# Two AdaLN-FFN blocks on one core: block 0 feature-major in batches of four heads, block 1 in groups of 1024 tokens with gate and up in seven products

## The chip, the cores and the metric

The kernel runs on one core of a Trainium2 chip. The metric is the device time of one execution in microseconds. Before the change the median of three runs is 1396.68 us (1396.57 to 1396.88). Engines are named as the profile names them: PE (TensorE), PEld (its weight loads), DVE (VectorE), ACT (ScalarE), POOL (GpSimd), SP (SyncE, here only an issuer of transfers).

## The reference, cut to what matters

The input x has 128 batches, 32 heads (tokens) and 512 features, in float32. Block 0 makes a long convolution along the 512 positions with one kernel per head, then a linear layer with a mixture of eight rank-16 experts. Block 1 makes a linear layer with one of 32 rank-16 adapters per batch, then a gated feed-forward with 1792 hidden units.

```python
# block 0, per head; u is x with positions past the batch's length set to 0
K = 2 * Re(einsum('hn,hnl->hl', Cs, exp(dtA * l)))        # kernel of each head
y = causal_conv(u, K) + u * D                             # masked again
x1 = x + y @ W_base.T + b_base + 2 * sum_e w_e (y @ A_e.T) @ B_e.T
# w: softmax over 8 experts, less a sigmoid threshold, clipped at 0, normalised

# block 1, on 4096 tokens; adapter a of the token's batch
z = x1 @ base_weight.T + base_bias + (x1 @ A_a.T) @ B_a.T
d = silu(z @ (gate_w * (gate_su @ gate_sv)).T) * (z @ (up_w * (up_su @ up_sv)).T)
out = x1 + d @ (down_w * (down_su @ down_sv)).T
```

## The kernel before

Every float32 product is split: an operand is the sum of a high part (fp32r) and a low part (the rest), and three matmuls make high x high, high x low and low x high. `split3` (L1144) issues these for a list of tiles. The high part is a copy on ACT (`high`, L614), the low part a subtraction on DVE (`low`, L804), so the page shows most of ACT's and DVE's work under L615 and L806, and most of PE's under L1149. The engines run separate programs and wait for each other by semaphores; each program is in order.

**Beginning.** DVE, POOL and ACT compute the exponents, phases, sines and decays from which the 32 kernels are made (L837 to L906). ACT waits for the scale rows (`s_scl`, four transfers into `down_w`, L388) before it loads `up_w` and makes the sines. POOL makes the low parts of the scale rows in nine pieces (`low_scales`, L561), some before and some after its part in the decays. PE makes the kernels in 16 rows (L1163 to L1170); they go to memory with zeros in front (`k_d`), and a transfer with a step of one element reads each back as a Toeplitz tile (`load_toep`, L411).

**Block 0** runs one turn per head (`turn` in every engine's program, in the order of `phase_a`, L327). In PE's turn h (L1182): LoRA and gates of head h (`ps_s`), the first half of its base product (`ps_b`), the mixture of head h-1, a scale tile, four transposes of y of head h+1 (`ps_ty`), the second half of the base product, a scale tile, the convolution of head h+2 (`ps_y`; the input `ut_r` is stationary, the Toeplitz tile moves), and the transpose of the weighted LoRA rows. DVE masks y, makes low parts, the gating chain on 8 experts (L975 to L1002), x1 with batches in the partitions (L1011) and the product of a scale tile with 448 or 512 columns of a weight (L953). gate_w, up_w and down_w stay in SBUF. x1 goes to memory.

**Block 1** runs 8 groups of 512 tokens (`group`, L1351). The head of a group, in two units of 256 tokens (`unit_in`, `unit_h`, `unit_z`), transposes x1 (`xt`) and the gathered adapter rows (`a_raw`) on PE and makes z. Then for each of 14 hidden chunks, 24 matmuls of 512 columns for gate and up and 12 for down into four output banks that stay open over the group; the split of the next weight chunk, SiLU, the product and its split run beside it. Gate, up and down chunks are split anew in each group.

Of the kernel before, what the change touches and what calls it, by code (L numbers as in the profile page):

```python
# [8 lines left out]
I32 = mybir.dt.int32  # L22
# [11 lines left out]
AGW = EXPERTS * RANK0 + EXPERTS + 2  # L34
# [4 lines left out]
GW = HID // KD  # L39

SC_MOV = (0, HID, 2 * HID)
SC_STAT = (2 * HID + DIM, 2 * HID + 2 * DIM, 2 * HID + 3 * DIM)
SC_ALL = 3 * HID + 3 * DIM
GT = 512
NG = BATCH * SEQ // GT
UT = 256
LA, LC = 16, 32

PH_S, PH_C, PH_Q, NPH = 0, LA + 2, 2 * LA + 2, 2 * LA + 2 + LC
NDEC = LA + LC  # L50
HQ = 16

# [10 lines left out]
H_BANK = ((3, 0), (1, 2))  # L63
Z_BANK = (((3, 1), (0, 2)), ((2, 2), (3, 2)))


def wait(eng, sem, value):

    if isinstance(value, int) and value <= 0:
        return  # L70
    eng.wait_ge(sem, value)


def build(nc, t):

    ctx = ExitStack()
    with ctx:
# [3 lines left out]
        def sb(name, shape, dt=F32, scope=ctx):  # L81
            return scope.enter_context(nc.sbuf_tensor(name, shape, dt))

        def ps(name, shape, scope):
            return scope.enter_context(nc.psum_tensor(name, shape, F32))


        gate_w = sb("gate_w", [P, KD, HID])
        up_w = sb("up_w", [P, KD, HID])
        down_w = sb("down_w", [P, CH, DIM])  # L90
        wstage = sb("wstage", [P, KD, DIM])
        ident = sb("ident", [P, P])
        bias1 = sb("bias1", [P, KD])
        blockmask = sb("blockmask", [P, UT])
        idx_i = sb("idx_i", [P, 2 * NG], I32)
        idx_f = sb("idx_f", [P, 2 * NG])
        idx_u = sb("idx_u", [P, 2 * NG], U32)
        rowid = sb("rowid", [P, 1])
        a_raw = sb("a_raw", [P, DIM])
        b_raw = sb("b_raw", [P, DIM])  # L100


        sa = ExitStack()
        base_r = sb("base_r", [P, 2, KD, DIM], F32R, sa)
        ag_raw = sb("ag_raw", [P, KD, AGW], F32, sa)
        ag_r = sb("ag_r", [P, KD, 2, AGW], F32R, sa)
        moeb_raw = sb("moeb_raw", [P, DIM], F32, sa)
        moeb_r = sb("moeb_r", [P, 2, DIM], F32R, sa)
        mask = sb("mask", [P, DIM], F32, sa)
        bias0 = sb("bias0", [P, DIM], F32, sa)  # L110
        len_i = sb("len_i", [P, 1], I32, sa)
        len_f = sb("len_f", [P, 1], F32, sa)
        nbthr = sb("nbthr", [P, 2], F32, sa)
        xa = sb("xa", [P, 2, KD, P], F32, sa)
        ut_r = sb("ut_r", [P, 2, 2, KD, P], F32R, sa)
        small = sb("small", [P, 2, 64], F32, sa)
        hw = sb("hw", [P, P], F32, sa)
        hwt_r = sb("hwt_r", [P, 2, 2, P], F32R, sa)
        ag_sum = sb("ag_sum", [P, AGW], F32, sa)
        scales_r = sb("scales_r", [P, SC_ALL], F32R, sa)  # L120

        s4 = ExitStack()
        pack = sb("pack", [P, 6, SEQ], F32, s4)
        mult = sb("mult", [P, NPH], F32, s4)
        offs = sb("offs", [P, 5], F32, s4)
        e_in = sb("e_in", [P, 2, SEQ], F32, s4)
        e_t = sb("e_t", [P, 2, SEQ], F32, s4)
        e_k = sb("e_k", [P, 2, SEQ], F32, s4)
        e_r = sb("e_r", [P, 2, SEQ], F32, s4)
        e_h = sb("e_h", [P, 2, SEQ], F32, s4)  # L130
        e_p = sb("e_p", [P, 2, SEQ], I32, s4)
        e_out = sb("e_out", [P, 2, SEQ], F32, s4)
        dpad = sb("dpad", [1, SEQ * LC], F32, s4)
        em1 = sb("em1", [P, SEQ], F32, s4)
        rho = sb("rho", [P, SEQ], F32, s4)
        theta = sb("theta", [P, SEQ], F32, s4)
        theta_h = sb("theta_h", [P, SEQ], F32R, s4)
        turns = sb("turns", [P, SEQ], F32, s4)
        theta_l = sb("theta_l", [P, SEQ], F32, s4)
        cw = sb("cw", [P, 18, SEQ], F32, s4)  # L140
        pfac = sb("pfac", [P, SEQ, LA], F32, s4)
        decay = sb("decay", [P, SEQ, NDEC], F32, s4)
        zeros = sb("zeros", [SEQ, 2, P], F32, s4)
        trig = sb("trig", [P, SEQ, NPH], F32, s4)
        GR, GI, INV2 = (cw[:, n, :] for n in (15, 16, 17))

        gate_flat = gate_w[:].rearrange("p k i -> p (k i)")
        ph_t, ph_h, ph_l = (gate_flat[:, n * SEQ * NPH:(n + 1) * SEQ * NPH].rearrange("p (h n) -> p h n", n=NPH)
                            for n in range(3))

        k_r = gate_flat[0:LA, 0:2 * SEQ * LC].rearrange("a (s h c) -> a s h c", s=2, c=LC).bitcast(F32R)

        scales_raw = down_w[:].rearrange("p c n -> p (c n)")[:, 0:SC_ALL]
        s4.close()
        toep = sb("toep", [P, 2, 2, DIM], F32R, sa)
        xr = sb("xr", [P, 2, DIM], F32, sa)
        ym = sb("ym", [P, DIM], F32, sa)
        yt_r = sb("yt_r", [P, 2, 2, KD, P], F32R, sa)
        x1t = sb("x1t", [P, 2, DIM], F32, sa)
        pa = ExitStack()  # L160
        ps_y = ps("ps_y", [P, DIM], pa)
        ps_ty = ps("ps_ty", [P, KD, P], pa)
# [135 lines left out]
        out_tok = out_d.rearrange("b h d -> (b h) d")  # L298

        def tile_ops(m, a, q):

# [1157 lines left out]
```

## Time and profile before

| | |
|---|---|
| profiled execution | 1396.25 us |
| its span, first to last instruction | 1394.4 us |
| median of three runs | 1396.68 us |
| PE busy | 1331.6 us (95%) |
| DVE busy | 747.3 us (54%) |
| ACT busy | 586.8 us (42%) |
| POOL busy | 122.6 us (9%) |
| moved by DMA | 90.92 MB, mean 65 GB/s |
| mean granted clock of PE | 0.990 |

A row of a timeline has the start, the duration, the engine, the source line, the operation, output <- inputs, the count of merged instructions, and in brackets the idle time before it and what ended it. Matmuls are pipelined, so a row's duration contains time in which the next row has begun; the distance from one start to the next is what a group of matmuls takes. 128*128 is the stationary tile, 128x512 the moving one.

### The profile page before, as it was taken

To read this page: it belongs to the slowest core of one execution; us is meant where nothing else is said; L and a number is where in the kernel's file an instruction comes from. 1 tells how busy PE (TensorE), PEld (TensorE's weight loads), DVE (VectorE), ACT (ScalarE), POOL (GpSimd) and SP (SyncE) were. 2 spreads that over 40 slices of the span, in tenths; PEclk is the share of its full clock that TensorE was granted. 3 is DMA by queue.
4 is the path that set the end of the run, shared out by engine and by line. 5 is a ranking of instruction groups with operands and counts; after the bars stand their busy time and mean duration, and the time that the engine had idled before them with its cause. 6 is when DMAs were issued, how large, how long until landed. Compare 5 with 4: busy or idle time off the path is not lost.

```text
span 1394.4 us, 20383 instructions
## 1 busy us (share of the span) xinstructions
PE 1331.6 (95%) x6866; PEld 1138.2 (82%) x6866; DVE 747.3 (54%) x1445; ACT 586.8 (42%) x1046; POOL 122.6 (9%) x95
## 2 busy tenths in 40 slices
PE   0689999999999999999999999999999999999999
PEld 0478888878888988888888889888988898889887
DVE  8779998885444434544344444444544354444433
ACT  1322333324554455444444553554455445443332
POOL 6531112121000000000000001000100010000000
PEclk9789999999999999999999999999999999999999
DMA  5347786742000300120012001200120020002000
GB/s 145 125 135 238 238 258 183 221 129 91 0 0 23 99 0 0 38 83 0 0 38 83 0 0 45 75 0 0 45 75 0 0 83 37 0 10 80 0 0 30
DMA packets 51012, 90.92 MB, mean 65 GB/s; under 512 B 5661, under 2 KB 13725, under 8 KB 50974
## 3 DMA queue, kind: packets, MB, share of 16 engines
q1 hardware_dynamic: 40094, 71.24, 15.8%
q10 hardware_dynamic: 8336, 11.01, 2.3%
q0 software_dynamic: 2560, 8.39, 2.0%
q8 instruction: 12, 0.20, 0.1%
q14 instruction: 10, 0.08, 0.0%
HBM read 73.65 MB, written 16.94 MB: 65 GB/s over the span
## 4 chain that ended last, share of the span: by engine, by line
PE 93%; DVE 4%; DMA 2%; ACT 1%; SPq 1%; issue 0%; ACTq 0%; DVEq 0%
PE bank L1149 53%; PE acc L1149 22%; PE ps_b L1149 7%; PE ps_y L1149 4%; PE ps_s L1196 2%; DMA down_w<-in_scales 1%; PE bank L1270 1%; PE ps_ty L1214 1%; PE ps_s L1198 1%; PE ps_w L1177 1%; PE bank L1253 1%; DVE small L988 0%; DVE ag_r L806 0%; DVE moeb_r L806 0%; PE ps_th L1233 0%
## 5 line engine op out<-in xcount | busy, mean ns | idle before, releaser
L1149 PE MATMUL acc<-down_r,act_r 128*128 128x512 f32 x1344 | 323.8, 390 | 0.0
L1149 PE MATMUL bank<-z_r,gate_r 128*128 128x512 f32 x1344 | 323.1, 389 | 0.5 <-DVE z_r L1066 0.5
L1149 PE MATMUL bank<-z_r,up_r 128*128 128x512 f32 x1344 | 322.9, 389 | 0.0
L1149 PEld LDWEIGHTS bank<-z_r,gate_r 128*128 128x128 f32 x1344 | 252.2, 188 | 53.1 <-DVE z_r L1066 0.9
L1149 PEld LDWEIGHTS bank<-z_r,up_r 128*128 128x128 f32 x1344 | 252.3, 188 | 52.4
L1149 PEld LDWEIGHTS acc<-down_r,act_r 128*128 128x128 f32 x1344 | 251.3, 188 | 51.8
L1081 DVE TENSOR_TENSOR act<-silu,bank 128x512 f32<-128x512 f32 x112 | 77.0, 688 | 364.4 <-PE bank L1149 351.9
L615 ACT ACTIVATE act_r<-act 128x512 fp32r<-128x512 f32 x112 | 70.9, 633 | 279.4 <-DVE act L1081 279.4
L760 ACT ACTIVATE silu<-bank 128x512 f32<-128x512 f32 x112 | 66.9, 597 | 135.9 <-PE bank L1149 135.5
L806 DVE TENSOR_TENSOR act_r<-act,act_r 128x512 fp32r<-128x512 f32 x112 | 77.5, 692 | 73.4 <-ACT act_r L615 73.4
L806 DVE TENSOR_TENSOR down_r<-down_w,down_r 128x512 fp32r<-128x512 f32 x112 | 77.4, 692 | 67.2 <-ACT down_r L615 66.5
L1149 PE MATMUL ps_b<-base_r,yt_r 128*128 128x512 f32 x384 | 104.7, 408 | 0.0
L1149 PE MATMUL bank<-xt_r,proj_r 128*128 128x256 f32 x768 | 103.1, 284 | 0.0
L1149 PEld LDWEIGHTS bank<-xt_r,proj_r 128*128 128x128 f32 x768 | 96.6, 192 | 0.0
L607 POOL DMA_INDIRECT a_raw<-in_lora_a,idx_u x16 | 15.3, 956 | 831.4 <-PE bank L1253 830.9
L615 ACT ACTIVATE down_r<-down_w 128x512 fp32r (+1 forms) x112 | 70.7, 631 | 24.6 <-PE acc L1149 24.1
L806 DVE TENSOR_TENSOR gate_r<-gate_w,gate_r 128x512 fp32r<-128x512 f32 x112 | 77.5, 692 | 0.0
L1149 PEld LDWEIGHTS ps_b<-base_r,yt_r 128*128 128x128 f32 x384 | 68.2, 191 | 11.3
L806 DVE TENSOR_TENSOR up_r<-up_w,up_r 128x512 fp32r<-128x512 f32 x112 | 76.7, 685 | 0.0
L615 ACT ACTIVATE gate_r<-gate_w 128x512 fp32r (+1 forms) x112 | 69.3, 618 | 0.0
L615 ACT ACTIVATE up_r<-up_w 128x512 fp32r (+1 forms) x112 | 69.2, 618 | 0.0
L1149 PEld LDWEIGHTS ps_y<-toep,ut_r 128*128 128x128 f32 x384 | 62.6, 193 | 6.7
(175 smaller groups left out, 1290.7 us busy)
## 6 DMA issues: line engine op xcount, KB each, us to landing
toep<-kernel_scratch SPq DMA_DIRECT2D x32, 512.0 KB, 5.4
xa<-in_x_t SPq DMA_DIRECT2D x32, 256.0 KB, 4.5
xr<-in_x SPq DMA_DIRECT2D x32, 256.0 KB, 2.9
x_scratch<-x1t SPq DMA_DIRECT2D x32, 256.0 KB, 3.1
res<-x_scratch SPq DMA_DIRECT2D x8, 1024.0 KB, 5.6
xt<-x_scratch SPq DMA_DIRECT2D x15, 512.0 KB, 3.8
out_x<-res SPq DMA_DIRECT2D x7, 1024.0 KB, 4.9
up_w<-in_up_wt ACTq DMA_DIRECT2D x1, 3584.0 KB, 11.2
```

The lines of the kernel that those rows point to most:

```text
L607: pool.indirect_dma_start(a_raw[:], None, t["lora_a"], row).then_inc(a_in, 16)
L615: return act.activation(out, in_, ACT.Copy)
L760: act.activation(silu[:], bank[2 * slot][:], ACT.Silu).then_inc(silu_done, 1)
L806: return dve.tensor_tensor(out, whole, high_.bitcast(F32), ALU.subtract)
L1081: dve.tensor_tensor(act32[:], silu[:], bank[2 * slot + 1][:], ALU.mult).then_inc(mul_done, 1)
L1149: last = pe.matmul(out, wk[a], xk[b], start=start and n == 0, stop=stop and n == total - 1)
L1177: pe.matmul(banks[a % 2][:, 0:width], lhs, rhs, start=True, stop=True).then_inc(s_wfull, 1)
L1196: pe.matmul(ps_s[:, 0:2 * AGW], yt[j][0], ag_r[:, j].rearrange("p s n -> p (s n)"), start=j == 0, stop=False)
L1198: last = pe.matmul(ps_s[:, 0:AGW], yt[j][1], ag_r[:, j, 0], start=False, stop=j == KD - 1)
L1214: last = pe.transpose(ps_ty[:, j, :], ym[:, j * P:(j + 1) * P], ident[:])
L1253: last = pe.transpose(bank[2][:, k * P:(k + 1) * P], a_raw[:, k * P:(k + 1) * P], ident[:])
L1270: last = pe.transpose(bank[j][:, kk * UT + tt * P:kk * UT + (tt + 1) * P], xt[:, tt, k * P:(k + 1) * P], ident[:])
```

## The change

The whole program is written anew; there are no loops in it any more, all heads, groups and pairs stand in a row. What differs in the work:

- **Layout.** Heads are handled in 8 batches of four (`HB = 4`). The convolution has the Toeplitz tile stationary and the input moving, so y comes with features in the partitions and is not transposed. y of four heads lies interleaved in `yt_r` (head innermost): a head's slice has a step of four elements. The base product and the mixture have features in the partitions too and run over four heads at once, 512 columns. x1 is made with features in the partitions, from xa, and stored so.
- **PE's slot s** of block 0: convolution of head s, mixture s-6, LoRA and gates of head s-1, once in four slots the transposes of the weighted LoRA rows, scale tiles, base product s-4. DVE does the gating chain once for four heads. The scale tiles of gate and up fall in 14 slots, those of down in 7.
- **Weights.** DVE multiplies the scales into gate and up in SBUF; POOL makes four combinations of their 128-row blocks (`comb`); plain blocks and combinations are stored to `ws_d`, down to `wd_d`, and block 1 loads them again in rounds of seven tiles.
- **Scales.** One transfer of 128 rows in place of four of 4; the high and low parts are made with four DVE operations instead of POOL's pieces. All of gate and up is loaded at the beginning, on ACT's queue, in 14 transfers; ACT waits for base_raw, ag_raw and moeb_raw before the sines.
- **Block 1** runs 4 groups of 1024 tokens. gate and up of a pair of hidden chunks and two halves of the tokens are a 2x2 product of blocks, made in seven products in place of eight, with sums on DVE and combinations of z made at the head of the group. The hidden values of the group stay in SBUF; then down runs over 28 (half, chunk) steps. Adapter A rows are gathered without a transpose, eight gathers per 256 tokens.

The core of the diff, ordered by engine (PE, DVE, ACT); lines that the parts above do not speak of are left out:

```diff
-            def group(g, last):
-                gate_up(g, 0)
-                gate_up(g, 1)
-                down(g, 0)
...
+            for s in range(SEQ):
+                conv(s)
+                if s >= 6:
+                    mixture(s - 6)
+                if s >= 1:
+                    lora_and_gates(s - 1)
+                if s >= HB and s % HB == 1:
+                    transpose_h(s // HB - 1)
...
+                if s >= HB:
+                    base(s - HB)
...
+            def lora_and_gates(h):
...
+                for k in range(KD):
+                    pe.matmul(ps_ag[:, 0:2 * AGW], yt_r[b % 2][:, 0, k, :, j], ag_r[:, k].rearrange("p s n -> p (s n)"),
+                              start=k == 0, stop=False)
...
+            def unit_stage(g):
+                lora_h(g, 0)
+                lora_h(g, 1)
+                project(g, 0, 0)
+                project(g, 0, 1)
+                lora_out(g, 0, 0)
+                lora_h(g, 2)
+                lora_h(g, 3)
...
+            def products(g, p):
+                n = PAIRS * g + p
+                for j in range(PRODS):
+                    pe.wait_ge(w_split, TILES * g + PRODS * p + j + 1)
...
+                    elif j == 4:
+                        pe.wait_ge(s1_made, n + 1)
+                    elif j == 5:
+                        pe.wait_ge(u3_made, n + 1)
...
+                        pe.wait_ge(c22_made, n + 1)
+                    for m in range(2):
+                        split3(PROD_BANK[j][:, m],
+                               [[w_r[:, j, part, 2 * P * m + P * k:2 * P * m + P * (k + 1)] for part in range(2)]
+                                for k in range(2)],
+                               [[z_r[g % 2][:, j, part, k] for part in range(2)] for k in range(2)],
+                               start=j < 4, more=j >= 4).then_inc(prod_done, 1)
...
+            for g in range(NG):
+                unit_stage(g)
+                for p in range(PAIRS):
+                    products(g, p)
+                down(g)
...
+            def pair(g, p):
...
+                w_low(q + 6)
+                w_low(q + 7)
+                dve.wait_ge(prod_done, 14 * n + 6)
+                dve.wait_ge(s1_made, n + 1)
+                wait(dve, mul_done, 4 * n)
+                dve.tensor_tensor(u2[:], s1[:], BB[:], ALU.add).then_inc(u2_made, 1)
+                w_low(q + 8)
...
+                dve.wait_ge(prod_done, 14 * n + 8)
+                dve.wait_ge(u2_made, n + 1)
+                dve.tensor_tensor(u3[:], u2[:], BC[:], ALU.add).then_inc(u3_made, 1)
+                dve.wait_ge(u3_made, n + 1)
+                dve.tensor_tensor(u3[:], u3[:], BD[:], ALU.add).then_inc(c22_made, 1)
+                w_low(q + 9)
+                dve.wait_ge(prod_done, 14 * n + 10)
+                multiply(g, p, 0, 2, g11[:], BA[:, 1])
...
+            def at_high(g, u):
+                if g:
+                    act.wait_ge(a_in, 128 * (UNITS * g + u + 1))
...
+                else:
+                    act.wait_ge(a_in, 128 * UNITS)
...
+                if s in (24, 26, 28, 30):
+                    at_high(0, (s - 24) // 2)
```

## Rows read from the trace of the kernel before

**Rows 1.** The page, part 1: busy time, share of the span, instructions of PE.

```profile
PE 1331.6 (95%) x6866; PEld 1138.2 (82%) x6866; DVE 747.3 (54%) x1445; ACT 586.8 (42%) x1046; POOL 122.6 (9%) x95
```

**Rows 2.** Windows: stretch, length, busy (x) PE PEld DVE ACT POOL, PEclk, DMA share, GB/s.

```profile
0.00:101.17 101.17, 47.28 (x280) 39.65 (x281) 81.28 (x140) 25.57 (x41) 54.78 (x34) 0.87 0.41 130
101.17:294.00 192.83, 192.83 (x1119) 169.62 (x1118) 176.65 (x496) 58.32 (x188) 34.86 (x27) 1.00 0.70 220
...
336.45:471.46 135.01, 134.55 (x675) 114.39 (x673) 57.44 (x94) 66.72 (x106) 3.78 (x4) 1.00 0.04 12
```

**Rows 3.** Timeline of PE in a group: start, duration, of up and down twelves.

```profile
353.57 2.88 PE L1149 MATMUL bank<-z_r,up_r 128*128 128x512 f32 x12
356.29 2.88 PE L1149 MATMUL acc<-down_r,act_r 128*128 128x512 f32 x12
```

**Rows 4.** Timeline of PE in the head of the second group.

```profile
454.67 1.60 PE L1149 MATMUL bank<-xt_r,proj_r 128*128 128x256 f32 x12
456.11 0.52 PE L1149 MATMUL bank<-hm_r,bg_r 128*128 128x256 f32 x3
456.47 1.60 PE L1149 MATMUL bank<-xt_r,at_r 128*128 128x256 f32 x12
```

**Rows 5.** Groups by line and form, DVE: count, busy us, mean ns of one.

```profile
L806 DVE TENSOR_TENSOR act_r<-act,act_r 128x512 fp32r<-128x512 f32 x112 | 77.5, 692 | 73.4 <-ACT act_r L615 73.4
...
L860 DVE TENSOR_TENSOR gate_w<-turns,mult 128x1056 f32<-128x1056 f32 x2 | 2.6, 1280 | 0.1
...
L889 DVE SCALAR_TENSOR_TENSOR cw<-trig 128x32 f32<-128x32 f32 x1 | 0.2, 205 | 0.0
...
L884 DVE SCALAR_TENSOR_TENSOR em<-e_p,em 128x32 f32<-128x32 f32 x1 | 0.2, 193 | 0.0
```

**Rows 6.** Timeline of PE in one turn of block 0.

```profile
132.09 0.37 PE L1196 MATMUL ps_s<-ag_r,yt_r 128*128 128x276 f32 x1
...
133.08 1.59 PE L1149 MATMUL ps_b<-base_r,yt_r 128*128 128x512 f32 x6
134.51 0.86 PE L1149 MATMUL ps_b<-moeb_r,hwt_r 128*128 128x512 f32 x3
135.21 0.37 PE L1177 MATMUL ps_w<-scales_r 128*128 x1
135.42 0.60 PE L1214 MATMUL ps_ty<-ident,ym 128*128 128x128 f32 x4
135.78 1.65 PE L1149 MATMUL ps_b<-base_r,yt_r 128*128 128x512 f32 x6
...
137.46 2.00 PE L1149 MATMUL ps_y<-toep,ut_r 128*128 128x512 f32 x12
139.31 0.29 PE L1233 MATMUL ps_th<-ident,hw 128*128 128x128 f32 x1
```

**Rows 7.** Timeline of POOL in block 1: a gather issued right behind another.

```profile
321.26 0.94 POOL L607 DMA_INDIRECT a_raw<-in_lora_a,idx_u  x1 [0.30 <-issue]
```

**Rows 8.** Timeline of ACT at the beginning: table load ahead of the sines.

```profile
29.74 1.28 ACT L633 ACT_TABLE_LOAD   x1 [29.74 <-DMA down_w<-in_scales]
```

**Rows 9.** Timeline of DVE at the beginning: one step on 32 elements.

```profile
41.08 3.96 DVE L896 TENSOR_TENSOR cw<-cw 128x32 f32<-128x32 f32 x1
```

**Rows 10.** Timeline of POOL at the same time.

```profile
40.96 4.03 POOL L569 TENSOR_TENSOR scales_r<-down_w,scales_r 32x1792 fp32r<-32x1792 f32 x1 [0.17 <-POOL zeros L578]
```

**Rows 11.** Timeline of PE at the beginning: kernels, and the first convolution.

```profile
48.30 1.88 PE L1165 MATMUL ps_y<-dpad,ident 1*16 1x512 f32 x2 [7.31 <-DVE pfac L906]
...
62.16 2.10 PE L1149 MATMUL ps_y<-toep,ut_r 128*128 128x512 f32 x12
```

**Rows 12.** DMA issues: count, KB each, median us from issue to landing.

```profile
out_x<-res SPq DMA_DIRECT2D x7, 1024.0 KB, 4.9
...
out_x<-res SPq DMA_DIRECT2D x4, 256.0 KB, 2.1
```

**Rows 13.** Timeline of PE at the end: the last down products.

```profile
1385.50 5.60 PE L1149 MATMUL acc<-down_r,act_r 128*128 128x512 f32 x24
```

More of the change, by code:

```diff
@@ L803, in _ @@
+            for g in range(NG):
+                unit_stage(g)
+                for p in range(PAIRS):
+                    pair(g, p)
+                down(g)
+        @block_.vector
         def _(dve):
@@ L1140, in _, with split3 @@
+            for g in range(NG):
+                unit_stage(g)
+                for p in range(PAIRS):
+                    pair(g, p)
+                down(g)
+        @block_.tensor
         def _(pe):
-            pe.sem_inc(down_done, 2)
-            pe.sem_inc(s_wmul, 2)
-            def split3(out, w, x, start=True, stop=True):
+            def split3(out, w, x, start=True, stop=True, more=False):
                 n, total = 0, len(w) * len(PASSES)
@@ new lines, in conv @@
+            def conv(h):
+                pe.wait_ge(ut_done, h + 1)
+                pe.wait_ge(toep_in[h % 2], 16 * (h // 2 + 1))
+                wait(pe, ym_done, h - 1)
+                if h < 2:
+                    pe.wait_ge(s_ks, 2)
+                for d in range(KD):
+                    last = split3(cv[h % 2][:, d * P:DIM],
+                                  [[toep[:, h % 2, part, d * P:(d + 1) * P] for part in range(2)]],
+                                  [[ut_r[:, h % 2, part, 0:DIM - d * P] for part in range(2)]],
+                                  start=d == 0, stop=d == KD - 1)
+                last.then_inc(conv_done, 1)
@@ new lines, in base @@
+            def base(n):
+                b, o = divmod(n, KD)
+                if n == 0:
+                    pe.wait_ge(s_wsp, 2)
+                if b == NB - 1 and o >= 2:
+                    pe.wait_ge(s_wmul, 2 * NGU + CH)
+                else:
+                    wait(pe, x1_done, n - 1)
+                split3(base_bank(n)[:], [[base_r[:, part, k, o * P:(o + 1) * P] for part in range(2)] for k in range(KD)],
+                       [[yt_r[b % 2][:, part, k].rearrange("p b h -> p (b h)") for part in range(2)]
+                        for k in range(KD)],
+                       stop=False).then_inc(base_done, 1)
@@ new lines, in mixture, with transpose_h @@
+            def mixture(n):
+                b, o = divmod(n, KD)
+                pe.wait_ge(hwt_done, b + 1)
+                split3(base_bank(n)[:], [[moeb_r[:, part, o * P:(o + 1) * P] for part in range(2)]],
+                       [[hwt_r[:, part] for part in range(2)]], start=False).then_inc(moe_done, 1)
+            def transpose_h(b):
+                pe.wait_ge(hw_done, b + 1)
+                wait(pe, hwt_done, b)
+                for j in range(HB):
+                    last = pe.transpose(ps_th[:].rearrange("p (b h) -> p b h", h=HB)[:, :, j], hw[:, j, :], ident[:])
+                last.then_inc(thw_done, 1)
@@ new lines, in lora_out @@
+            def lora_out(g, half, o):
+                for u in (2 * half, 2 * half + 1):
+                    pe.wait_ge(hm_split, UNITS * g + u + 1)
+                    pe.wait_ge(bg_split, UNITS * g + u + 1)
+                    last = split3(unit_cols(Z_BANK[half][o], u),
+                                  [[bg_r[:, u % 2, part, o * P:(o + 1) * P] for part in range(2)]],
+                                  [[hm_r[:, u % 2, part].rearrange("p (n b) -> p n b", n=NB) for part in range(2)]],
+                                  start=False, stop=u % 2 == 1)
+                last.then_inc(z_full, 1)
@@ L1390 @@
+            for g in range(NG):
+                unit_stage(g)
+                for p in range(PAIRS):
+                    products(g, p)
+                down(g)
 def kernel(**inputs):
```

1866 lines of the change are left out of this document (1001 added, 865 removed).

## The prediction

> **What bounds the kernel now.** The page comes first: PE is busy for 95% of the span [rows 1]. The windows by stage say where it is not [rows 2]: before 101.17 us, where the heads begin to run back to back, PE works 47.28 us, at a granted clock of 0.87, beside a VectorE that is busy for 81.28 us; after that PE is busy in all 192.83 us of the heads and in 134.55 of the 135.01 us of the first group of block 1, at a clock of 1.00. So two things count: the path through the other engines up to the first heads, and PE's own work after it. The durations of matmuls overlap, so that work is taken from the distances between starts in PE's timeline: 12 matmuls of 512 columns begin 2.72 us after the 12 before them, though each twelve lasts 2.88 us [rows 3]; 12 of 256 columns take 1.44 us and 3 of them 0.36 us [rows 4].
>
> **Part 1, gate and up.** Now 8 groups x 14 chunks x 24 matmuls of 512 columns, 2688 in all. After: 4 groups x 7 pairs x 7 products x 12, 2352. That is 28 twelves less, 28 x 2.72 = 76 us. Down keeps 4 x 28 x 12 = 1344. The products add combinations of weights, made by POOL in block 0 and written to memory, combinations of z at the head of each group, and sums of products. VectorE's work per pair, by its rows [rows 5]: 7 splits and 4 hidden products of 512 elements at 0.69 us, and 5 sums of 1024 elements at 1.28 us (the row has 1056), 14.0 us beside 7 x 2.72 = 19.04 us of PE. The order matters as well, as three products add onto a bank that holds an earlier one. Counted from the pair's start: products 2 and 3 end at 8.2 and 10.9 us; VectorE adds u2 until 9.4, splits a tile until 10.1, and adds u3 until 12.2, and product 5, which needs it, starts at 13.6. The sum that product 6 needs is there at 13.4 and wanted at 16.3; the last sum ends some 1.3 us after the pair and is wanted 2.7 us after it. I take no stall here. Below nothing it can't go, since PE's count is fixed; the other end is in the rivals.
>
> **Part 2, the head of a group.** Now x1 and the adapter rows are transposed on PE. After, per 1024 tokens: 4 lora_h of 12 x 256 columns, 8 project of 12 x 512, 8 lora_out of 6 x 256: 4 x 1.44 + 8 x 2.72 + 8 x 0.72 = 33.3 us. A group of 512 tokens now takes 135.0 us, of which 14 x 3 x 2.72 = 114.2 us are gate, up and down, so its head takes 20.8 us and two take 41.6: 8.3 us less per new group. After the last z, VectorE has 8 subtractions and 10 splits, in turn with ScalarE. By 0.69 us each and the waits between, the last split ends 9 us after PE is done with the head; the copy of product 0 waits for it and ends at 10 us (wanted at 10.9), and then u3 ends at 15 us where product 5 could start at 13.6. I take 1.4 us of stall per group and 3 us in the first, where weight splits lie between: 7 us. The bounds are 0 and 4 x 5 us.
>
> **Part 3, a head of block 0.** A turn now, from start to start [rows 6]: 0.99 us for LoRA and gates, 1.43 + 1.48 for the base product (before and behind a transpose), 0.70 mixture, 0.35 for four transposes of y, 0.2 for each of two scale tiles, 1.85 for the convolution, 7.27 us with what lies between. After, the four transposes go, since the convolution gives y with its features in the partitions; the others keep their counts and widths. From the start of convolution 4 to the end of convolution 31: 28 x 1.84 + 27 x 0.99 + 27 x 2.91 + 25 x 0.70 = 174, 11 slots with four 256-column scale products at 0.5 us and 6 with two of 512 at 0.42 us, 8, and 7 x 0.35 for transposing h, 2.5: 185 us. VectorE has four 512-element operations (2.8 us), the addition, 1.4 us of scaling in the slots that have it, and once in four slots the whole gating chain of some 4.2 us: 4.3 to 7 us in a slot of 6.5 to 7, where one slot may run over as the next is short.
>
> ScalarE has one wait that may show. at_high in slot 24 waits for all 32 gathers of adapter rows, and POOL starts those once the last plain weight block is stored, about 4 us after convolution 19. A gather is issued every 0.94 + 0.30 us [rows 7]: 40 us and some 3 to land, which is about 14 us after convolution 24. Behind it on ScalarE stand the splits of the next u and y, which convolution 26 needs at 11.5 us: 5 us of stall by this, with bounds of 0 and 12 us.
>
> Memory traffic grows by 12.8 MB of weight blocks and 7.3 MB for down. Slots 1 to 18 then move some 29 MB in 126 us, 233 GB/s; the heads now run at 220 GB/s with a DMA share of 0.70 [rows 2], which makes 314 at a full share, and each Toeplitz tile is asked for two convolutions ahead (13 us). Nothing is charged; at 200 GB/s it would be 20 us.
>
> **Part 4, up to the first heads.** The sines wait on ScalarE until 29.74 us for four small scale transfers to down_w [rows 8]; these become one transfer over all partitions. POOL's low scale parts go: VectorE's step of 32 elements at 41.08 us lasts 3.96 us [rows 9] while POOL is in such a piece, from 40.96 us for 4.03 us [rows 10]. Against that, the sines now wait for base_raw, fifth of the large loads on SP's queue, beside 7.3 MB on ScalarE's; I expect it at 27 us, 18 to 36 being possible. The kernels' products start at 48.30 and the first convolution at 62.16 us [rows 11]; I take 9 us off both, 53 us (50 to 62). Slots 0 to 3 are VectorE's: scales 6.4 us, indices 1.9, the weights' low parts 4, and 4.6 us of head work per slot, so convolution 4 starts at 75 us (70 to 92) where it now starts at 101.17 us [rows 2].
>
> **Part 5, between the blocks and the end.** After convolution 31 PE still has 5 base products, 7 mixtures, 2 LoRA steps and a transpose, 21.8 us. Then x1 of the last four features is made, split and used, a chain of VectorE and ScalarE of 1.6 us per feature that ends 4.5 us after PE's last mixture. At the end, the last tiles leave in one transfer of 1 MB, 4.9 us to landing, where four of 256 KB now need 2.1 [rows 12]; with 0.7 for the sum and 0.4 for the issue, 6 us after the last matmul, which now ends at 1391.1 us, 3.3 us before the span [rows 13].
>
> **The sum.** Convolution 4 at 75, convolution 31 ends at 75 + 185 + 5 = 265; x1 complete at 265 + 26.3 = 291; the head of group 0 ends 32 us later, 323. Then 28 x 19.04 + 112 x 2.72 + 3 x 33.3 + 7 = 945, so 1268; the end makes 1274. The profiled execution lies 1.85 us above its span (1396.25 and 1394.4) and the median of the runs 0.4 us above that: 1277 us.
>
> **A rule against it.** PE's stationary tiles for LoRA and gates are now read with a step of 4 fp32, as are the head slices on ScalarE and VectorE. The nearest rows are two VectorE operations of 32 elements [rows 5]: 205 ns where both inputs step by 66 elements, 193 ns where all are contiguous, so a step costs VectorE at most 0.4 ns per element, 0.2 us in a tile; no row shows PE. The Trainium skill (SBUF — State Buffer, Specifications (TRN2)) says that SBUF has lines of 16 bytes and needs two hits in a line for full bandwidth, and a step of 4 fp32 hits each line once. By the rule the sum would be that of rival A; by the VectorE rows it stays at 1277.
>
> **Rivals.** A, the stepped weight loads take twice as long: the eight loads of a head set the 0.99 us of its LoRA step, so 0.99 us more for each of 32 heads: 1277 + 32 = 1309. For it: these loads lie behind matmuls of 276 and 138 columns, too short to cover more; against it, the VectorE rows.
> B, sums and hidden products do not keep up in part: each of the 28 pairs loses 1.3 us where product 5 or 6 waits, 1277 + 36 = 1313. For it: u3 has only 1.4 us to spare; against it, 5 us in a pair in which VectorE has nothing to do.
> C, slower than before: the same place, but VectorE's work and waits for ScalarE last longer than PE's seven products. The time is 1277 + 28 x (L - 19.04), L being VectorE's time for a pair; it decides from L = 23.3 us, and with L = 24 us the kernel takes 1416. Against it: 14.0 us by rows; it would need the five wide sums, of which an input and the timing come from PSUM, at over 3 us each.
> D, the beginning is freer than I think: no stall for the gathers, convolution 4 at 70 us, no stall at the heads of groups: 1277 - 5 - 5 - 7 = 1260.
> That the change doesn't do what it says (fewer matmuls) is not open: the counts are in its loops.
>
> **Chances.** My forecast 0.62, with its own range 1265 to 1292; A 0.15, B 0.10, C 0.04, D 0.09. The range of 1262 to 1314 takes in A and B, leaves out C and the lower half of D, and holds the bounds of the stalls one at a time. A measurement of this kernel tells 0.2% from no change; all but C are far beyond it: faster 0.95, same 0.01, slower 0.04.
>
> **What would show it.** Right: starts of successive products 2.72 us apart through a pair; group heads of 33 to 35 us; slots of 6.5 to 7 us; a wait of some us on ScalarE for gathers near slot 24; the first convolution near 53 us. Wrong: PE idle before products 5 and 6 of every pair (B, C); a LoRA step of 2 us (A); the sines later than 35 us; PE idle inside the heads for toep.

## The result and the profile after

The changed kernel takes 1316.9 us (median of 4 runs, 1315.0 to 1318.3), the kernel before 1396.6: a ratio of 0.943, with a 95% interval of 0.941 to 0.945. The forecast was 1277 us with a range of 1262 to 1314, so the direction was right and the time 40 us too low, 3 us above the range.

Where the 40 us lie is seen when the span of the profiled execution (1316.0 us) is cut at the marks of the prediction. The views are the windows by stage; the columns are those of [rows 2].

```profile
0.00:85.73 85.73, 35.34 (x230) 30.63 (x230) 60.62 (x114) 23.80 (x26) 25.61 (x26) 0.93 0.64 210
85.73:301.23 215.50, 208.55 (x1035) 187.58 (x1036) 148.42 (x274) 75.21 (x108) 78.32 (x84) 0.96 0.68 217
301.23:363.75 62.52, 59.14 (x297) 50.63 (x297) 32.42 (x68) 23.45 (x49) 9.12 (x10) 0.97 0.33 114
363.75:608.50 244.75, 241.81 (x1106) 201.29 (x1105) 157.65 (x225) 107.54 (x184) 35.66 (x36) 1.00 0.37 122
```

Convolution 4 starts at 85.73 us (forecast 75); from there to the end of convolution 31 it takes 215.50 us (190, with the wait for gathers); from there to the first product of block 1 62.52 us (58). The fourth row is a whole group of block 1, 244.7 us where the prediction's terms make 33.3 + 7 x 19.04 + 28 x 2.72 + 1.4 = 244.1. All of block 1, from 363.75 to the last matmul at 1310.9, takes 947 us (945), and the end 5.1 us (6). So 10.7 + 25.5 + 4.5 + 2.2 - 0.9 = 42 us, the distance of the span from the 1274 us of the sum, and nearly all of it lies in block 0.

What PE waits for in the whole span, the four largest (engine, tile and line, releaser: us, times, longest):

```profile
PE ps_scale L1334 <- ACT trig L661: 43.2, 1, 43.2
PE ps_base L1327 <- DVE x1t L1043: 8.5, 2, 6.9
PE bank_c L1327 <- DVE u L1270: 6.4, 4, 1.7
PE ps_conv L1327 <- DVE ut_r L887: 2.9, 2, 2.7
```

Three things stand out: the sines release PE at 43.2 us, one wait of 6.9 us for the sum that forms x1, and four waits of at most 1.7 us in block 1. A fourth is in no list of waits, as PE is busy in it. This is a turn of block 0 in PE's timeline (start, duration; one LoRA step is four such pairs of matmuls):

```profile
133.72 0.92 PE L1327 MATMUL ps_base<-hwt_r,moeb_r 128*128 128x512 f32 x3
134.48 0.29 PE L1369 MATMUL ps_ag<-ag_r,yt_r 128*128 128x276 f32 x1
134.61 0.33 PE L1371 MATMUL ps_ag<-ag_r,yt_r 128*128 128x138 f32 x1
134.77 0.47 PE L1369 MATMUL ps_ag<-ag_r,yt_r 128*128 128x276 f32 x1
...
136.18 0.68 PE L1407 MATMUL ps_scale<-scales_r 128*128 128x256 f32 x4
136.70 2.91 PE L1327 MATMUL ps_base<-yt_r,base_r 128*128 128x512 f32 x12
```

The LoRA step runs from 134.48 to 136.18, 1.70 us, where [rows 6] have 0.99. The groups by line and form (count, busy us, mean ns) tell why, from 100 to 240 us for the weight loads and VectorE, from the whole span for ScalarE. The first line is the same load in the kernel before, from 100 to 300 us:

```profile
L1196 PEld LDWEIGHTS ps_s<-ag_r,yt_r 128*128 128x128 f32 x112 | 21.8, 194 | 0.0
```
```profile
L1369 PEld LDWEIGHTS ps_ag<-ag_r,yt_r 128*128 128x128 f32 x74 | 24.1, 325 | 0.9
...
L643 ACT ACTIVATE yt_r<-ym 128x512 fp32r<-128x512 f32 x32 | 36.4, 1137 | 127.7 <-DVE ym L1029 127.7
...
L887 DVE TENSOR_TENSOR yt_r<-ym,yt_r 128x512 fp32r<-128x512 f32 x19 | 21.4, 1126 | 9.2 <-ACT yt_r L643 9.2
L887 DVE TENSOR_TENSOR ut_r<-xa,ut_r 128x512 fp32r<-128x512 f32 x19 | 20.4, 1073 | 4.1 <-ACT ut_r L643 4.0
```

A weight load of y with its step of 4 fp32 lasts 325 ns; in the heads of the kernel before the same loads, contiguous, have a mean of 194. ScalarE's copy that writes y stepped lasts 1137 ns (599 before, where it reads PSUM), VectorE's stepped subtractions 1126 and 1073 (684 before, both).

ScalarE's timeline of the beginning (ACTq is an issue of a transfer):

```profile
15.44 5.88 ACTq L649 DMA_DIRECT2D up_w<-in_up_wt  x1
...
31.78 1.75 ACTq L649 DMA_DIRECT2D up_w<-in_up_wt  x1
33.56 1.28 ACT L643 ACT_TABLE_LOAD   x1 [33.56 <-issue]
34.85 2.98 ACT L643 ACTIVATE scales_h<-scales_raw 128x3328 fp32r<-128x3328 f32 x1
...
38.92 1.28 ACT L661 ACT_TABLE_LOAD   x1
```

ScalarE does nothing but issue its fourteen loads from 3.33 to 33.53 us, one of them for 5.88 us, and then makes three copies; the sines begin at 40.2 and end at 43.0. VectorE's arguments for them are complete at 29.9 us. In the kernel before ScalarE issues one transfer ahead of the sines:

```profile
29.28 0.44 ACTq L621 DMA_DIRECT2D up_w<-in_up_wt  x1
```

The wait of 6.9 us, by the timelines of POOL, ScalarE and PE:

```profile
208.21 1.12 POOL L602 DMA_INDIRECT a_first<-in_lora_a,ia_u  x1 [5.50 <-DMA gate_up_scratch<-up_w]
...
249.61 0.94 POOL L602 DMA_INDIRECT a_first<-in_lora_a,ia_u  x1 [0.30 <-issue]
...
252.49 0.63 ACT L643 ACTIVATE at_r<-a_first 128x512 fp32r<-128x512 f32 x1 [9.28 <-DMA a_first<-in_lora_a,ia_u]
...
256.54 5.49 PE L1327 MATMUL ps_base<-yt_r,base_r 128*128 128x512 f32 x12 [6.95 <-DVE x1t L1043]
```

POOL issues the 32 gathers in 42 us, at the spacing of [rows 7]; ScalarE stands 9.28 us before the first split, VectorE behind it, and PE 6.95 us before a base product, as VectorE makes the sum that frees its bank only after the split. That product then lasts 5.49 us where the others last 2.92: PE, which had stood idle, runs it at the lower of its two clocks, 1.2 GHz in place of 2.4. The window of this product has a granted clock of 0.50 (the columns of [rows 2]):

```profile
256.54:262.03 5.49, 5.49 (x13) 4.32 (x14) 4.12 (x6) 2.06 (x4) 0.00 (x0) 0.50 0.86 239
```

In block 1 the same views show what the prediction had counted. A pair of group 0 in PE's timeline, the first pair of group 1, and the third sums in VectorE's:

```profile
386.32 2.88 PE L1327 MATMUL bank_a<-z_r,w_r 128*128 128x512 f32 x12
389.04 2.88 PE L1327 MATMUL bank_d<-z_r,w_r 128*128 128x512 f32 x12
...
625.45 2.97 PE L1327 MATMUL bank_c<-z_r,w_r 128*128 128x512 f32 x12 [1.57 <-DVE u L1270]
...
397.40 1.22 DVE L1270 TENSOR_TENSOR u<-u,bank_c 128x1024 f32<-128x1024 f32 x1 [0.90 <-PE bank_c L1327]
398.65 1.22 DVE L1272 TENSOR_TENSOR u<-u,bank_d 128x1024 f32<-128x1024 f32 x1
```

Products start 2.72 us apart. The third sum ends at 398.62 us, 1.3 us before the product that needs it (399.92); only in a group's first pair does PE wait, 1.57 us in this one. In a steady pair of 19.04 us VectorE is busy 12.8 us and idle 6.2.

### The profile page after: what moved, and what is told of

It reads as the page before. It is cut to its first block, busy times and chain, and to the rows that moved or that the text cites. A ratio compares the mean times of both kernels' runs of the same rounds, so it can differ in the third digit from the quotient of the medians.

```text
span 1316.0 us, 15711 instructions
## 1 busy us (share of the span) xinstructions
PE 1242.5 (94%) x5832; PEld 1050.7 (80%) x5832; DVE 849.5 (65%) x1308; ACT 528.4 (40%) x875; POOL 219.7 (17%) x221
## 4 chain that ended last, share of the span: by engine, by line
PE 86%; DVE 5%; POOL 2%; ACTq 2%; ACT 2%; issue 2%; DMA 1%; SPq 0%; POOLq 0%; DVEq 0%
PE bank_c L1327 20%; PE bank_a L1327 19%; PE bank_d L1327 19%; PE bank_b L1327 13%; PE ps_base L1327 6%; PE ps_conv L1327 3%; POOL a_first L602 2%; ACTq L649 2%; PE ps_ag L1369 2%; PE ps_ag L1371 1%; DVE w_r L887 0%; DVE z_r L887 0%; PE ps_scale L1407 0%; PE ps_scale L1327 0%; DVE u L1270 0%
## 5 line engine op out<-in xcount | busy, mean ns | idle before, releaser
L887 DVE TENSOR_TENSOR w_r<-raw,w_r 128x512 fp32r<-128x512 f32 x308 | 208.0, 686 | 36.5 <-ACT w_r L643 36.5
L643 ACT ACTIVATE w_r<-raw 128x512 fp32r<-128x512 f32 x308 | 183.6, 620 | 67.3 <-PE bank_b L1327 50.1
L602 POOL DMA_INDIRECT low_raw<-in_lora_a,ia_u x96 | 99.7, 1039 | 607.2 <-DVE at_r L887 510.9
L1327 PE MATMUL bank_c<-z_r,w_r 128*128 128x512 f32 x672 | 161.9, 390 | 6.4 <-DVE u L1270 6.4
L1327 PE MATMUL bank_a<-z_r,w_r 128*128 128x512 f32 x672 | 161.6, 389 | 1.2 <-ACT s L836 1.2
L1327 PE MATMUL bank_d<-z_r,w_r 128*128 128x512 f32 x672 | 161.4, 389 | 0.0
L1327 PEld LDWEIGHTS bank_c<-z_r,w_r 128*128 128x128 f32 x672 | 125.8, 188 | 34.0 <-issue 8.0
L1327 PEld LDWEIGHTS bank_a<-z_r,w_r 128*128 128x128 f32 x672 | 125.8, 188 | 27.5 <-issue 1.6
L1327 PEld LDWEIGHTS bank_d<-z_r,w_r 128*128 128x128 f32 x672 | 126.2, 188 | 26.2
L1327 PE MATMUL ps_base<-yt_r,base_r 128*128 128x512 f32 x360 | 90.9, 402 | 8.5 <-DVE x1t L1043 8.5
L643 ACT ACTIVATE yt_r<-ym 128x512 fp32r<-128x512 f32 x32 | 36.4, 1137 | 127.7 <-DVE ym L1029 127.7
```

Source lines behind the costliest of these rows:

```text
L602: pool.indirect_dma_start(dst, None, t["lora_a"], bass.IndirectOffsetOnAxis(ap=ia_u[:, sample:sample + 1], axis=0)).then_inc(a_in, 16)
L643: return act.activation(out, in_, ACT.Copy)
L887: return dve.tensor_tensor(out, whole, high_.bitcast(F32), ALU.subtract)
L1327: last = pe.matmul(out, wk[a], xk[b], start=start and n == 0, stop=stop and n == total - 1, skip_group_check=more)
```

## The experiments

All times are medians of 4 runs, and the kernel before took 1396.0 to 1396.9 us beside them. Executions of one kernel differ by up to 0.4%, so a difference under 3 us is not read.

**The weight loads.** Three kernels change only how the stationary tiles of LoRA and gates are read: from another tensor, so that LoRA and gates are not those of y, with a step of 1, 2 or 4. The diffs show the first of the two lines in each.

```diff
# loads_step1
-yt_r[b % 2][:, 0, k, :, j], ag_r[:, k]
+moeb_r[:, 0, 0:P], ag_r[:, k]
# loads_step2
+moeb_r[:, 0, 0:2 * P:2], ag_r[:, k]
# before_step4 (the kernel before)
-yt[j][0], ag_r[:, j]
+moeb_r[:, 0, 0:DIM:4], ag_r[:, j]
```

> The changed kernel, but the stationary tiles of LoRA and gates are read from 128 contiguous columns of the expert matrix (moeb_r) in place of the stepped y; LoRA and gates are then computed from the wrong tile, all counts, waits and widths stay. Theory (the stepped weight loads are what was under-sized): in the trace of after these loads last 325 ns each, in that of before 194 ns, and the LoRA step runs from 1.90 us against 0.99 us. Contiguous, the step is back at 0.99 us: 32 x 0.91 = 29 us less. Some is given back in slot 24, since POOL's gathers keep their pace: the five slots from their first issue are 4.5 us shorter and the wait there grows by that, from 7.0 to about 11.5 us. 1317 - 29 + 4.5 = 1292 us. Rival (the step is long for another reason: the batch, its bank or the waits of the sums): the loads change, the step stays at 1.9 us, 1317 us.

> As loads_step1, but the 128 columns are read with a step of 2 fp32 (8 bytes) from 256 columns of the expert matrix; LoRA and gates again use the wrong tile. Theory (a load costs by how many of its elements lie in one 16-byte stretch): two of each four are used, so the loads are as with step 1, 190 to 200 ns, the step 0.99 us, 1292 us. The Trainium skill (SBUF - State Buffer, Specifications (TRN2)) has the rule behind this, two hits in a line for full bandwidth. Rival (any step costs the same): loads of 325 ns, the step 1.9 us, 1317 us. Between the two: the cost grows with the step, loads of 240 to 260 ns, some 1305 us.

> The kernel before with only this added: its eight LoRA loads per head read 128 columns of the expert matrix with a step of 4 fp32 (LoRA and gates use the wrong tile). Theory: loads of 325 ns in place of 194, the LoRA step 1.9 us in place of 0.99, and as PE sets the pace of the heads, 32 x 0.91 = 29 us: 1396.6 + 29 = 1426 us. Rival (the loads of before have time to spare behind its longer slots): under 5 us, 1397 to 1402 us.

Measured: 1306.5, 1305.6 and 1424.5 us (ratio to the kernel before 1.020, 1.018 to 1.022). The loads, in this order:

```profile
L1369 PEld LDWEIGHTS ps_ag<-ag_r,moeb_r 128*128 128x128 f32 x128 | 24.2, 189 | 4.6 <-issue 2.2 <-DVE yt_r L887 1.1
```
```profile
L1369 PEld LDWEIGHTS ps_ag<-ag_r,moeb_r 128*128 128x128 f32 x128 | 24.9, 195 | 4.6 <-issue 2.2 <-DVE yt_r L887 1.1
```
```profile
L1196 PEld LDWEIGHTS ps_s<-ag_r,moeb_r 128*128 128x128 f32 x128 | 41.7, 326 | 1.4 <-DVE yt_r L806 1.4
```

A load takes 189 ns at step 1, 195 at step 2, 326 at step 4. So of the three steps tried only that of 4 costs, which uses a single fp32 of each 16 bytes. The Trainium skill (SBUF — State Buffer, Specifications (TRN2)) has it so: lines of 16 bytes, two hits in a line for full bandwidth; these runs agree. In the kernel before, whose heads PE paces, the stepped loads alone cost 27.8 us, 0.87 per head. In the changed kernel the step falls from 1.70 to 0.90 us (the theory had 1.90 and 0.99, the 1.90 from a step behind a convolution), but the time only by 10.4 us, not 25. The PE waits of loads_step1 have part of the rest:

```profile
PE ps_base L1327 <- DVE x1t L1043: 15.8, 10, 10.4
```

The wait for the gathers has grown from 6.9 to 10.4 us, and beside it stand nine others on VectorE, 5.4 us together, where the changed kernel has one of 1.6. So the loads are a cause, with 0.80 us per head, and something behind them is nearly as late.

**All of y contiguous.** y is stored by head; the banks of base and mixture then have their columns in head order, and the step that makes x1 reads them with a step of 128 fp32.

```diff
-yt_r = [P, 2, KD, P, HB]
+yt_r = [P, 2, KD, HB, P]
...
-base_bank(n)[:].rearrange("p (g n) -> p g n", g=8)
+base_bank(n)[:].rearrange("p (h g b) -> p g b h", h=HB, g=8)
```

> The changed kernel with y kept by head (k, head, sample) in place of (k, sample, head): the high copy and the low part are written contiguous, the LoRA tiles are loaded contiguous, base and mixture have their columns in head order, and the one stepped access left is the read of the finished bank where x1 is made. Nothing is left out. Theory: the LoRA step at 0.99 us gives 29 us, of which 4.5 us goes into the wait for gathers, as in loads_step1. The copies by ScalarE (1137 to 600 ns) and VectorE (1126 to 690 ns) lie off the path in the steady heads and on it in the four first slots, 4 x 0.9 = 3.6 us more: 1288 us. Rival: those copies are on the path of more slots, each of the 28 other heads gains up to 0.9 us more, 1263 us. Other rival: the stepped read of the bank lasts over 1.1 us where it now takes 0.75 us and VectorE becomes late in the scaling slots: 1295 to 1300 us.

Measured: 1301.7 us; the theory said 1288, so it missed by 14. The copies did become short (ScalarE 632 ns, VectorE 702), and the stepped read of the bank cost nothing (748 ns, 749 before). But the faster heads ran into transfers. From SP's issues, PE's timeline and the windows of this kernel:

```profile
207.49 0.67 SPq L380 DMA_DIRECT2D xa<-in_x_t  x1
...
223.44 5.49 PE L1328 MATMUL ps_base<-yt_r,base_r 128*128 128x512 f32 x12 [3.11 <-DVE x1t L1043]
...
247.32 5.49 PE L1328 MATMUL ps_base<-yt_r,base_r 128*128 128x512 f32 x12 [7.24 <-DVE x1t L1043]
...
210.00:220.00 10.00, 10.00 (x60) 8.87 (x58) 3.44 (x6) 0.99 (x3) 7.56 (x9) 1.00 1.01 360
```

The seventh batch of x is asked for behind four loads of down and a store, the DMA engines are at a full share (1.01, 360 GB/s), and ScalarE and VectorE stand until it lands. PE waits 3.11 us there and 7.24 us for the gathers, and each time the next product runs at the low clock, 2.6 us longer: 15.5 us in all. But the gathers' 9.8 us of it were there before (9.5 in the changed kernel), and the theory counted a wait of 11.5, so only the 5.7 us for x are new. Some 4 us more of the 14 are the LoRA step, which falls by 0.77 us on average (1.71 to 0.95, from starts) and not by 0.91. The rest, with shorter waits for VectorE among it, was not separated.

**The beginning.** The fourteen loads of gate and up are issued by SP behind its own, not by ScalarE.

```diff
 # ScalarE's block
-act.dma_start(gu[m][:, :, cols], ...)
 # SP's block, behind rank_rows
+sp.dma_start(gu[m][:, :, cols], ...)
```

> The changed kernel with one thing moved: the fourteen 512 KB loads of gate and up are issued by SP, behind its own first loads, and no longer by ScalarE. Theory (issuing holds the engine): in the trace of after ScalarE is in these issues from 3.3 to 33.5 us, and only then makes three copies (4.3 us) and the sines, which end at 43.0 us, though VectorE's arguments are there at 29.8 us and base_raw has landed at 26.8. Without the issues the copies are done before the arguments, and the sines end at 31.5 to 33 us: the first convolution at 51 to 52 us (62.2), all later marks 10 to 11 us earlier, 1306 us. Rival (the cause that the prediction named: the sines wait for base_raw to land, behind 7.3 MB on another queue): the copies and sines follow its landing, now at 26.8 us, so 36 us for the sines, 1310 us, if its landing is not changed by the order. Other rival: SP is then itself held in the issues until 45 us or more, and stores the zeros of the kernels late: no gain, 1315 to 1317 us.

Measured: 1308.7 us, 8.2 less. ScalarE's timeline in it:

```profile
18.92 0.66 ACT L648 ACTIVATE ag_r<-ag_raw 128x552 fp32r<-128x552 f32 x1 [2.48 <-DMA base_raw<-in_base_wt]
...
29.95 0.45 ACT L661 ACTIVATE trig<-ph_t 128x288 f32<-128x288 f32 x1 [4.41 <-DVE ph_t L951]
30.30 1.11 ACT L661 ACTIVATE trig<-ph_t,offs 128x256 f32<-128x256 f32 x2
```

base_raw lands by 18.9 us, the copies are done at 20.1, and the sines follow VectorE's arguments and end at 31.4. The first convolution starts at 53.4 us, convolution 4 at 76.8. SP is in the same issues until 34.0 us, but its next work comes at 36.7. The edit also lets base_raw land earlier (26.8 us in the changed kernel), so the gain alone does not rule out the rival, a wait for base_raw. The traces do: in the changed kernel ScalarE's next work begins 6.8 us after it has landed, when the last issue is out, and here the sines wait for VectorE.

**The gathers.** Only the slots change in which ScalarE and VectorE split the gathered rows.

```diff
-if s in (24, 26, 28, 30): at_high(0, (s - 24) // 2)
+if s in (27, 28, 29, 30): at_high(0, s - 27)
```

> The changed kernel with the four splits of gathered adapter rows in slots 27 to 30 in place of 24, 26, 28 and 30. Theory: the last of 32 gathers is issued at 249.6 us and landed at 252.4, slot 27 begins about 254 us, so nothing waits; the wait of 6.95 us before the base product goes, and with it the 2.6 us by which that product runs longer at the lower clock that follows it: 1317 - 9.5 = 1307 us. Rival: the wait goes elsewhere, as slots 29 and 30 now hold a split each beside two scalings of down, or the transfers behind the same slots are late: 1312 to 1317 us.

Measured: 1306.4 us, 10.5 less, as the theory had it. From convolution 4 to the end of convolution 31 it takes 205.8 us instead of 215.5, all but 0.3 of it busy: 9.7 us, the 9.5 of the wait and the slow product.

**All three, and the order of transfers.** all_three joins y by head, the loads on SP and the splits (in slots 28 to 31). In all_three_x_first SP also asks for x before the loads of down and the store of x1:

```diff
+if s >= 9 and s % HB == 1 and XSLOTS <= (s - 1) // HB + 1 < NB:
+    sp.wait_ge(x1_done, HB * ((s - 9) // HB + 1))
+    load_x((s - 1) // HB + 1)
...
-    for c in range(4):
+    for c in range(2):
         load_down(c)
+if s == DN_SLOTS[0]:
+    for c in range(2, 4):
+        load_down(c)
```

> The changed kernel with y kept by head, the loads of gate and up issued by SP, and the splits of gathered rows in slots 28 to 31; nothing is left out. If the three places are separate, the gains add: y_by_head 15 us, 10 to 11 us at the start, 9.8 us of wait and lower clock at slot 25 as seen in y_by_head: 1317 - 35.5 = 1281 us. Rival: as the heads run faster, memory traffic becomes the limit (in y_by_head the x of the seventh batch is asked for at 207.5 us, behind four loads of down and a store, and ScalarE waits for it; PE then stands 3.1 us): this wait grows by what is gained elsewhere in the heads, 1285 to 1292 us.

> As all_three, and SP asks for the next batch of x before the loads of down and the store of x1, with only two of the four loads of down in the same slot. Theory (order of transfers, not their sum): the wait for x near slot 24 goes, 3.1 us and the 2.6 us at the lower clock behind it: 5.7 us less than all_three, 1275 us. Rival (the sum of the bytes is the limit): the wait moves to toep or to the first weights of down, and the time is that of all_three within 2 us.

Measured: 1284.4 and 1278.8 us. The first lies between the gains added (1281) and the rival (1285 to 1292); the second is 5.5 us faster, against 5.7 expected, so it was the order of these transfers and not their sum. It is the fastest kernel here, 0.915 of the kernel before (0.914 to 0.917). Its stages, cut at the same marks:

```profile
0.00:75.14 75.14, 35.74 (x231) 30.49 (x231) 59.30 (x114) 22.85 (x26) 24.85 (x26) 0.89 0.74 239
75.14:261.80 186.66, 184.36 (x1036) 161.81 (x1036) 137.88 (x273) 60.51 (x107) 78.14 (x84) 1.00 0.79 249
261.80:326.28 64.48, 59.20 (x298) 50.17 (x298) 32.68 (x69) 23.68 (x50) 9.13 (x10) 0.95 0.33 118
```

Convolution 4 at 75.14 us (forecast 75), convolution 31 ends at 261.8 (265), the first product at 326.3 (323). These are the prediction's marks within 4 us, with one difference: its 265 holds 5 us of waiting for gathers, which this kernel does not have. Its heads take 186.7 us from convolution 4 on, where the prediction's sum without that wait was 185. What separates the changed kernel from these marks is a layout, an issuing engine, the slots of four splits and the order of some transfers.

**What stands behind the weight loads.** Both kernels have the late splits and x first, and keep ScalarE's loads; step1_late_x has only the LoRA loads contiguous, y_late_x all of y.

> The changed kernel with contiguous LoRA loads (from the expert matrix, so LoRA and gates use the wrong tile), the splits of gathered rows in slots 28 to 31, and x asked for before the loads of down. It asks why loads_step1 gained 10 us and not 25. Theory (the gain was given back in waits that the faster heads meet, above all the one for gathers): with that wait away, the LoRA step at 0.90 us in place of 1.70 gives 0.80 x 27 to 32 heads = 22 to 26 us below gather_late: 1306.4 - 24 = 1282 us. Rival (VectorE and ScalarE, whose stepped copies of 1.1 us stay here, cannot follow slots of 6.5 to 7 us): a batch of four slots takes 27.8 us as in loads_step1, where 30.3 is the pace of after, so 7 x 2.5 = 18 us, 1289 us.

> The changed kernel with y kept by head, late splits and x first, but with the loads of gate and up still issued by ScalarE; nothing is left out. Against all_three_x_first it lacks the earlier start alone: the first convolution at 62 us in place of 54, so 1278.8 + 8.3 = 1287 us if the places are separate. Against step1_late_x it has contiguous copies of y on ScalarE and VectorE (0.5 and 0.4 us less per head): if these lie off the path the two agree within 2 us, if VectorE sets the pace y_late_x is 5 to 10 us faster.

Measured: 1294.2 and 1288.6 us. The windows from convolution 4 to the end of convolution 31, one row of each:

```profile
85.60:277.22 191.62, 188.23 (x1035) 164.26 (x1036) 148.20 (x273) 70.46 (x107) 81.81 (x84) 0.99 0.78 243
```
```profile
82.76:269.34 186.58, 184.24 (x1035) 161.86 (x1036) 137.59 (x273) 60.41 (x107) 76.72 (x84) 1.00 0.80 249
```

Against the 205.8 us of gather_late, the loads alone give 14.2 us (the first theory's 22 to 26 is not reached) and the short copies of y another 5.0, together 19.2 us. VectorE is busy 10.6 us less in the second row. Some 2.4 of the 5.0 us are convolution 4 and the LoRA step behind it (3.78 and 1.78 us against 2.15 and 0.98): step1_late_x has waited for VectorE just before and runs them at a granted clock of 0.50. In the slots behind, it has six waits for the sum that forms x1, 2.5 us together, and y_late_x none. So with fast loads PE no longer paces every slot, and the stepped copies of ScalarE and VectorE, hidden in the changed kernel, come onto the path, for a few us.

**x by head as well.** all_three_x_first with x stored by head, so that the copies of u are contiguous too; the step that makes x1 then reads x with a step of 128 fp32.

```diff
-xa = [P, XSLOTS, KD, P, HB]
+xa = [P, XSLOTS, KD, HB, P]
```

> As all_three_x_first, and x too lies by head (k, head, sample), so ScalarE's and VectorE's copies of u are contiguous; x1 is made from two inputs with a step of one sample, one of them now x. Nothing is left out. Theory: in the first four slots, where the copies are on the path, 4 x 0.5 to 0.9 us; nothing in the others, which PE paces: 1276 us. Rival: the read of x with its 512-byte step makes the step that forms x1 longer by some 0.4 us, VectorE gains nothing, 1278 to 1279 us.

Measured: 1283.4 us, 4.6 more than all_three_x_first and more than theory or rival. Convolution 4 does start 2.2 us earlier (72.97 us), as the theory had it, but the heads and what follows lose more. The step that makes x1, in this kernel and in that one (from 90 to 240 us):

```profile
L1048 DVE SCALAR_TENSOR_TENSOR x1t<-ps_base,bias,xa 128x512 f32<-128x512 f32 x22 | 25.2, 1143 | 1.1
```
```profile
L1047 DVE SCALAR_TENSOR_TENSOR x1t<-ps_base,bias,xa 128x512 f32<-128x512 f32 x22 | 16.5, 749 | 1.0
```

Some 0.39 us moved from the copies to this step, and this step frees the bank of the next base product: PE waits for it in 10 places (6.4 us) where all_three_x_first has 2 (3.5 us).

**The slack in a pair.** VectorE makes the third sum three times, so that two more sums stand ahead of the product that needs it.

```diff
+step(dve.tensor_tensor(u3[:], u2[:], BC[:], ALU.add))
+step(dve.tensor_tensor(u3[:], u2[:], BC[:], ALU.add))
 dve.tensor_tensor(u3[:], u2[:], BC[:], ALU.add).then_inc(u3_made, 1)
```

> The changed kernel in which VectorE makes the third sum of each pair three times over (the same numbers), so 2 more sums of 1.2 us stand ahead of product 6 of 7 of each pair. In the trace of after the sum ends 1.3 us before that product starts, and VectorE idles 5.3 us in a pair of 19.04 us. Theory (the bound is the chain to that product, as the prediction counted it): 2.5 - 1.3 = 1.2 us in 24 pairs and 2.5 us in the first pair of each of 4 groups, where the wait is there already: 29 + 10 = 39 us, 1356 us. Rival (VectorE's sum of work is the bound, 5.3 us are free): only the four first pairs lose, 10 us, 1327 us.

Measured: 1371.5 us, 54.6 more. From PE's timeline, a steady pair and a group's first:

```profile
405.68 2.96 PE L1329 MATMUL bank_c<-z_r,w_r 128*128 128x512 f32 x12 [1.20 <-DVE u L1272]
...
641.26 4.33 PE L1329 MATMUL bank_c<-z_r,w_r 128*128 128x512 f32 x12 [4.09 <-DVE u L1272]
```

PE waits in all 28 pairs, 1.20 us in a steady one where 1.2 was expected, so the chain to this product is the bound and not VectorE's idle time (6.2 us in a steady pair, not the 5.3 of the expectation). In sum PE's waits for these sums grow from 6.4 to 45.1 us, by the 39 us of the theory. The other 16 us were not expected. A steady pair becomes 1.43 us longer, 0.23 more than the wait, 5.5 us in 24 pairs; and the product behind a first pair's wait of some 4.1 us lasts 4.33 to 5.46 us in place of 2.97, at a granted clock of 0.50 to 0.67, some 8 us in four pairs.

## Why the prediction missed, step by step

- **Part 1, gate and up: right.** 2.72 us a product, no wait in a pair, VectorE idle for 6.2 us of it (5 forecast) and 1.3 us to spare before the third sum is needed (1.4). u3_thrice shows that this margin, not the sum of work, was the number to count.
- **Part 2, the head of a group: right.** 821.37 to 854.74 us in the third group, 33.4 (33.3). Stalls of 1.57 in groups 1 to 3 (1.4) and 1.2 + 1.7 in the first (3).
- **Part 3, a head of block 0: the term of the LoRA step failed.** It was taken as 0.99 us and is 1.70; 27 of them make 19.2 us between convolutions 4 and 31. The prediction had this as rival A, at 0.99 us per head and a chance of 0.15. It set the rule aside on two VectorE operations of 32 elements [rows 5], 205 against 193 ns. That reading was wrong even for VectorE: over 512 elements a step costs 0.42 us (1126 ns, and 702 in y_by_head), twice the 0.2 us drawn from those rows. And it was no evidence for PE's loads. Rival A's size was close where PE paces everything (27.8 us in before_step4, 32 forecast). It does not all come back: contiguous loads alone give 14.2 us. ScalarE's stepped copies were not priced.
- **Part 3, the wait for gathers: the cause right, path and size off.** The prediction let it reach PE through the input of convolution 26. It reached PE one product earlier, by VectorE: the split of the gathered rows stood ahead of the sum that frees the bank of a base product. 5 us forecast; 6.95 us of wait and 2.6 us for the product that restarts at 1.2 GHz, 9.5 in all; gather_late gives 10.5 back. The lower clock after a stall was left out of the sum.
- **Transfers: nothing charged, and right for the changed kernel,** whose span shows no wait of PE for weights, x or a Toeplitz tile. It held because the heads were slow: in y_by_head the same burst costs 5.7 us.
- **Part 4, the beginning: the step failed, by a term put at nothing.** The first convolution was to come 9 us earlier, at 53; it starts at 62.21, where it was [rows 11]. What the prediction looked at, the landing of base_raw, was at 26.8 us and harmless. What it left out is that ScalarE itself issues the fourteen loads: before, it issued one, at 29.28 us for 0.44; now the issues hold it for 30 us, and the sines end at 43.0 us (the prediction's own sign of being wrong was later than 35). loads_on_sp puts the first convolution at 53.4. Of convolution 4's 10.7 us, 8.9 go by this; that convolution itself also ran at the low clock (3.78 us instead of 2.03), 1.75 us more in the next stage.
- **Part 5: near.** x1 complete at 329.8 - 301.2 = 28.6 us after convolution 31 (26.3); two LoRA steps are 1.4 longer and a wait for x1 is 1.6. The head of group 0 then takes 34.0 us (32), the end 5.1 us (6), as the store of 1 MB landed in 4.1 us and not 4.9 [rows 12].

Between convolutions 4 and 31 the miss is 19.2 + 4.5 + 1.75 = 25.5 us. That it fits so closely is in part luck: by the starts in PE's timeline the base products take 3.6 us less than the sum had, and the other terms some 3.9 us more. That two of these steps would fail together was not in the range, which took in one rival at a time.

## What to carry to other kernels

A layout that spares a transpose must be priced on each engine that then reads or writes with a step, from operations as long as its own, and best by one that loads weights. An engine that issues many large loads ahead of its arithmetic is itself held while they go out, here for 30 us; give them to one with nothing to do then. When a bound is removed, look for what stands close behind it: here the copies, the gathers and the order of transfers each took back part of the gain.

## What the runs showed of the hardware

- A weight load of 128 x 128 fp32 takes 189 ns at a step of 1, 195 at 2 and 326 at 4 elements; with y stepped by 4 in place of contiguous (the changed kernel against y_by_head) VectorE's 512-element subtraction goes from 702 to 1126 ns, ScalarE's copy from 632 to 1137.
- VectorE's read of a PSUM bank with a step of 128 fp32 costs nothing (748 ns against 749); the same step on its SBUF input makes the operation 1143 ns.
- Of ScalarE's fourteen issues of 512 KB transfers the first took 0.47 us and the longest 5.88 us of the engine's time, all of them 30 us.
- After waits of 3.11, 6.95 and 7.24 us the next twelve matmuls took 5.49 us (2.92 otherwise), at a granted clock of 0.50; after four waits of 4.1 to 4.2 us 4.33 to 5.46, at 0.50 to 0.67; after waits of 1.6 us 2.97 to 3.01, at 1.00.
